# A graph network whose loop bounds are read two to a register load

## The chip, the cores and the metric

The kernel runs on one core of a Trainium2 chip. The metric is the time of one execution on the device, in microseconds; of several runs the median is taken. Beside those runs one execution is profiled, and every number from a trace below belongs to that execution.

## The reference

There are 3125 nodes with 256 features and 50000 edges, sorted by their target `dst`. Cut to what matters:

```python
# first layer: weighted sum over the edges, then a linear map
h = segment_sum(edge_weight[:, None] * x[src], dst, 3125)
x = layernorm(x + h @ L0_W.T + L0_b)
# second layer, five times: mean over the edges, a tenth of the start, linear map, relu
x0 = out = x
for _ in range(5):
    agg = segment_sum(out[src], dst, 3125) / max(degree, 1)
    out = relu((0.1 * x0 + 0.9 * agg) @ L1_W)
x = layernorm(x + out)
```

Which edge belongs where is in the data, so it must be found out on the chip.

## The kernel before

The kernel builds the matrix of the graph densely and then multiplies with it. Nodes are cut into 25 blocks of 128 (`NB`), and each block of targets into 8 windows of 16 (`WPB`, `WIN`). The edges are cut into chunks of 128, one edge per partition. A step takes two chunks (`Q`). For a step of a window DVE makes one-hot rows: L696 marks the source's place in its block, L698 marks target and source block as one of 400 columns, L702 scales the first with the low part of the weight. ACT scales with the high part (L462) and with the low part of the second chunk (L465). PE multiplies the marks into PSUM with three matmuls of 400 columns per chunk: L884 counts edges, L887 and L890 sum weights. POOL (L363) computes the scalars with which the rows are compared. At the end of a window ACT copies both banks out (L474, L477) and DVE the rest of the weights (L684).

Each window has one first step, with row buffers of its own, and as many further steps as the data asks for: a loop whose two bounds are registers (L256, L257 in `all_steps`). In this data 132 further steps are run in 94 of the 201 windows. The bounds for all windows are computed once by DVE into two small tables of 16-bit numbers, `bounds` (for each block 8 ends of loops and 8 first chunks) and `first_bounds`. PE, DVE, ACT and POOL each run this program by themselves and each read the bounds of a block into their own registers at the block's start (L247 in `load_block`), the first window's in `load_first` (L239, L240). POOL reads the first chunks too, hence 16 registers a block where the others read 8.

The order of the work is written out by hand for each engine. Block 0 is run alone; blocks 1 to 22 in a loop of 11 turns with two blocks each (L941 on PE, L732 on DVE, L511 on ACT); blocks 23 and 24 in a loop of their own. In the loop the first layer's product for the block before is mixed in between the windows: PE transposes the weights (L900), ACT copies them (L486), PE multiplies them with the node values (L910), DVE adds the product (L710). PE runs a window one ahead of the copies of ACT.

Before a window's first step PE clears both banks with a matmul of one column each (L877), with `start=True`; all other matmuls of the window then have `start=False` and add up. After the window stage (from about 890 us) come the layer normalization and the five layers of L975 matmuls.

Of the kernel before, what the change touches and what calls it, by code (L numbers as in the profile page):

```python
# [4 lines left out]
def gnn_resnorm_kernel(  # L5
# [22 lines left out]
    F32, F16, BF16, I32, U16 = (mybir.dt.float32, mybir.dt.float16, mybir.dt.bfloat16, mybir.dt.int32, mybir.dt.uint16)  # L28
# [5 lines left out]
    NB = -(-N // P)  # L34
    TAIL = N - (NB - 1) * P
    KC = D // P
    WIN = 16
    WPB = P // WIN
# [5 lines left out]
    NCH = 4 * NR  # L44
# [55 lines left out]
    wadj0, o = place("wadj0", (P, 2, NB, P), F16, y_end)  # L100
# [5 lines left out]
    o = key_rows[0][1]  # L106
    wadjT, o = place("wadjT", (P, 2, 2, 2, P), F16, o)

    bounds, o = place("bounds", (1, NB, 2, WPB), U16, o)
    first_bounds, o = place("first_bounds", (1, 4), U16, o)  # L110
    win_key, o = place("win_key", (P, NWP, 4), BF16, o)
    iota_lo, o = place("iota_lo", (P, P), F16, o)
    scal, o = place("scal", (P, 3, Q, 4), F32, o)
    assert o <= h_start

    w0, o = place("w0", (P, KC, D), F32, y_end)
    w0T, o = place("w0T", (P, KC, 2, D), F16, o)
    bias, o = place("bias", (P, D), F32, o)

    dst_raw, o = place("dst_raw", (P, ROW), I32, adj_start)  # L120
    src_raw, o = place("src_raw", (P, ROW), I32, o)
    wgt_raw, o = place("wgt_raw", (P, ROW), F32, o)
    src_hi, o = place("src_hi", (P, ROW), I32, o)
    src_lo, o = place("src_lo", (P, ROW), I32, o)
    dst_win, o = place("dst_win", (P, ROW), I32, o)
    key_f, o = place("key_f", (P, ROW), F32, o)
    src_lo_f, o = place("src_lo_f", (P, ROW), F32, o)
    chunk_rng, o = place("chunk_rng", (P, 2, 4), F32, o)
    ones16, o = place("ones16", (P, P), F16, o)
    rng_rows, o = place("rng_rows", (P, 2, 4, P), F16, o)  # L130
    chunk_no, o = place("chunk_no", (P, 2, 4, NR), F32, o)
    win_no, o = place("win_no", (P, 2), F32, o)
    active, o = place("active", (P, 2, NCH), F32, o)
    cand, o = place("cand", (P, 2, NCH), F32, o)
    win_rng, o = place("win_rng", (P, 2, 2), F32, o)
    win_rng16, o = place("win_rng16", (P, 2, 2), F16, o)
# [9 lines left out]
    o = shared  # L146
# [86 lines left out]

    def window_registers(eng, name):

        return [eng.alloc_register(f"{name}{i}") for i in range(1 + 2 * WPB)]

    def load_first(eng, regs):
        eng.load(regs[WPB - 1:WPB + 1], first_bounds[0:1, 0:2])  # L239
        eng.load(regs[2 * WPB:2 * WPB + 1], first_bounds[0:1, 2:3])  # L240
        return (eng.snap(regs[WPB - 1], min_val=0, max_val=MOST), eng.snap(regs[WPB], min_val=0, max_val=MOST),
                eng.snap(regs[2 * WPB], min_val=0, max_val=NCH))

    def load_block(eng, regs, d, chunks=False):
        eng.reg_mov(regs[0], regs[WPB])
        n = 2 if chunks else 1
        eng.load(regs[1:1 + n * WPB], bounds[0:1, bass.ds(d, 1), 0:n, :].rearrange("o d m w -> o (d m w)"))  # L247
        ends = [eng.snap(regs[i], min_val=0, max_val=MOST) for i in range(WPB + 1)]
        first = [eng.snap(regs[1 + WPB + i], min_val=0, max_val=NCH) if chunks else None for i in range(WPB)]
        return [(ends[i], ends[i + 1], first[i]) for i in range(WPB)]  # L250

    def all_steps(eng, pair, side, window, one_step):
# [7 lines left out]
    with nc.Block() as block:  # L260
# [566 lines left out]
        def _(pe):  # L827
# [43 lines left out]
            def window_products(w, pair, side, window):  # L871

                pe.wait_ge(cnt_copied, w + 1)
                pe.wait_ge(wgt_copied, w + 1)

                for bank in (CNT + side, WGT + side):
                    nc.tensor.matmul(ps[:, bank, NB * WIN:NB * WIN + 1], identh[:], identh[:, 0:1],  # L877
                                     start=True, stop=True, skip_group_check=True)

                def one_step(s, before, this, step):  # L880
                    for q in range(Q):
                        keys = key_rows[s][:, q].rearrange("p b j -> p (b j)")
                        pe.wait_ge(key_made[s][q], this)
                        nc.tensor.matmul(ps[:, CNT + side, 0:NB * WIN], lo_rows[s][:, q, 0, :], keys,  # L884
                                         start=False, stop=True, skip_group_check=True)
                        pe.wait_ge(wh_made[s][q], this)
                        nc.tensor.matmul(ps[:, WGT + side, 0:NB * WIN], lo_rows[s][:, q, 1, :], keys,  # L887
                                         start=False, stop=True, skip_group_check=True)
                        pe.wait_ge(wl_made[s][q], this)
                        nc.tensor.matmul(ps[:, WGT + side, 0:NB * WIN], lo_rows[s][:, q, 2, :], keys,  # L890
                                         start=False, stop=True, skip_group_check=True).then_inc(rows_used[s][q], 1)

                all_steps(pe, pair, side, window, one_step)
# [120 lines left out]
```

## Time and profile before

| What | us |
|---|---|
| Median of three runs | 1759.55 (1756.76 to 1764.29) |
| The profiled execution | 1762.26 |
| Its span, first to last instruction | 1760.5 |
| PE busy | 1555.5 |
| DVE busy | 923.0 |
| ACT busy | 804.4 |
| POOL busy | 199.2 |
| L975, the five layers' matmuls | 731.3 busy |
| L884, L887, L890 together | 706.6 busy |

Busy time of matmuls counts each from start to modelled end, and they overlap; so it says more than the work of the array. Instructions that only move registers, branch or load registers don't count as busy at all. They run on the sequencer of an engine (written PEq or PEldq, DVEq, ACTq, POOLq), and where they hold an engine up the views call it "issue" or name the sequencer. The granted clock is given as a share of the full one: 1.00 is 2.4 GHz, 0.50 is 1.2 GHz, a mean between them is a mixture.

### The profile page before, as it was taken

Reading aid. Unit: us, or ns where it says so; the run is one execution under the profiler, and the core shown is the slowest. Engines: PE = TensorE matmul, PEld = TensorE weight load, DVE = VectorE, ACT = ScalarE, POOL = GpSimd, SP = SyncE. Lnnn points to the kernel's source line nnn. Section 1 sums busy time; section 2 is a strip of 40 time slices with the busy share of each in tenths; the row PEclk is TensorE's granted clock in tenths of the full one; section 3 lists DMA queues with packets and bytes.
Section 4 is the critical chain, followed back from the end, with each engine's and each line's share of the span. In section 5 each row is a group of like instructions: output and inputs, shape, how many; then the busy total and the mean of one; then the engine's idle time right before and its main releaser. Section 6 shows DMA issues by size and latency. Waiting matters only on the chain.

```text
span 1760.5 us, 46492 instructions
## 1 busy us (share of the span) xinstructions
PE 1555.5 (88%) x13011; PEld 1203.9 (68%) x13012; DVE 923.0 (52%) x3136; ACT 804.4 (46%) x2168; POOL 199.2 (11%) x736
## 2 busy tenths in 40 slices
PE   0677889989888988888866999999999999999997
PEld 0423456656565665666445888888888888888886
DVE  3556789878788887887664222222222222222433
ACT  0357779878788887887654111111111111111000
POOL 1422222222111111111033000000000000000000
PEclk9999999999999999999788999999999999999999
DMA  2000000000000000000013000000000000002002
GB/s 95 1 1 1 1 2 0 1 1 0 1 1 1 1 1 1 1 1 1 1 52 119 22 21 21 19 21 21 21 21 19 19 21 21 21 18 99 22 25 77
DMA packets 29895, 34.85 MB, mean 20 GB/s; under 512 B 2648, under 2 KB 28741, under 8 KB 29672
## 3 DMA queue, kind: packets, MB, share of 16 engines
q1 hardware_dynamic: 29800, 33.88, 5.9%
q14 instruction: 72, 0.59, 0.1%
q8 instruction: 23, 0.38, 0.1%
HBM read 24.12 MB, written 9.75 MB: 19 GB/s over the span
## 4 chain that ended last, share of the span: by engine, by line
PE 77%; DVE 8%; issue 6%; ACT 3%; DVEq 2%; DMA 1%; POOLq 1%; SPq 1%; POOL 0%; ACTq 0%
PE ps L975 40%; PE ps L910 10%; PE ps L400 6%; PE ps L884 5%; PE ps L887 5%; PE ps L890 5%; PE ps L900 4%; PE ps L389 2%; DVE lo_rows L696 1%; DVEq L247 1%; DVE h L710 1%; DMA wgt_raw<-in_edge_weight 1%; DVE key_rows L698 1%; ACT lo_rows L462 1%; ACT wadj L474 1%
## 5 line engine op out<-in xcount | busy, mean ns | idle before, releaser
L975 PE MATMUL ps<-z,adj 128*128 128x256 f16 x6250 | 731.3, 273 | 3.4 <-DVE z L800 2.1
L975 PEld LDWEIGHTS ps<-z,adj 128*128 (+1 forms) x6250 | 609.6, 98 | 90.0 <-issue 4.8
L462 ACT ACTIVATE lo_rows<-lo_rows,scal 128x128 f16<-128x128 f16 x666 | 239.8, 400 | 81.1 <-DVE lo_rows L696 81.0
L884 PE MATMUL ps<-key_rows,lo_rows 128*128 128x400 f16 x666 | 235.0, 353 | 27.3 <-DVE key_rows L698 24.9
L910 PE MATMUL ps<-y,wadjT 128*128 (+1 forms) x1875 | 242.8, 277 | 4.3 <-ACT wadjT L486 2.3
L887 PE MATMUL ps<-key_rows,lo_rows 128*128 128x400 f16 x666 | 235.7, 354 | 2.6 <-ACT lo_rows L462 2.0
L890 PE MATMUL ps<-key_rows,lo_rows 128*128 128x400 f16 x666 | 235.9, 354 | 1.9 <-DVE lo_rows L702 1.0
L696 DVE TENSOR_SCALAR lo_rows<-iota_lo,scal 128x128 f16<-128x128 f16 x666 | 165.7, 249 | 109.7 <-issue 55.5
L910 PEld LDWEIGHTS ps<-y,wadjT 128*128 128x128 f16 x1875 | 182.1, 99 | 53.8 <-ACT wadjT L486 8.9
L363 POOL TENSOR_TENSOR scal<-tab,win_key 128x4 f32 (+1 forms) x666 | 144.9, 219 | 651.2 <-ACT lo_rows L462 273.6
L710 DVE TENSOR_TENSOR h<-ps,h 128x512 f32<-128x512 f32 (+1 forms) x325 | 203.6, 661 | 16.1 <-PE ps L910 15.8
L698 DVE TENSOR_SCALAR key_rows<-iota_key,scal 128x400 f16<-128x400 f16 x666 | 210.9, 317 | 0.5 <-issue 0.5
L427 DVE TENSOR_TENSOR z<-ps,z 128x256 f32 (+1 forms) x126 | 53.5, 425 | 258.5 <-ACT z L423 258.0
L486 ACT ACTIVATE wadjT<-ps 128x512 f16<-128x512 f16 (+1 forms) x325 | 172.2, 576 | 16.5 <-PE ps L900 16.3
L417 DVE TENSOR_TENSOR outT<-ps,outT 128x256 f16<-128x256 f32 x151 | 63.6, 421 | 199.3 <-ACT outT L410 199.3
L900 PE MATMUL ps<-identh,wadj 128*128 128x128 f16 x1250 | 103.3, 222 | 54.5 <-issue 51.8
L423 ACT ACTIVATE z<-ps 128x256 f32 (+1 forms) x126 | 48.2, 383 | 218.4 <-PE ps L400 218.4
L684 DVE TENSOR_TENSOR wadj<-ps,wadj 128x400 f16<-128x400 f32 x200 | 114.1, 570 | 59.0 <-ACT wadj L474 56.2
L565 ACT ACTIVATE outb<-pre 128x256 f32<-128x256 f32 x100 | 41.6, 416 | 210.3 <-DVE pre L794 210.3
L474 ACT ACTIVATE wadj<-ps 128x400 f16<-128x400 f32 x200 | 100.2, 501 | 74.5 <-PE ps L890 67.5
L900 PEld LDWEIGHTS ps<-identh,wadj 128*128 128x128 f16 x1250 | 85.8, 99 | 68.5 <-issue 63.9
L465 ACT ACTIVATE lo_rows<-lo_rows,scal 128x128 f16<-128x128 f16 x333 | 131.0, 393 | 0.0
(117 smaller groups left out, 1111.0 us busy)
## 6 DMA issues: line engine op xcount, KB each, us to landing
base_ring<-base_scratch SPq DMA_DIRECT2D x125, 128.0 KB, 2.0
x_scratch<-h SPq DMA_DIRECT2D x5, 640.0 KB, 2.9
base_scratch<-base_ring SPq DMA_DIRECT2D x25, 128.0 KB, 1.7
h<-x_scratch SPq DMA_DIRECT2D x1, 3200.0 KB, 11.3
h<-in_x SPq DMA_DIRECT2D x1, 3072.0 KB
result<-h SPq DMA_DIRECT2D x4, 640.0 KB
result<-h SPq DMA_DIRECT2D x1, 512.0 KB
w<-in_L_gnn_W SPq DMA_DIRECT2D x1, 256.0 KB, 10.7
```

Source lines behind the costliest of these rows:

```text
L363: nc.gpsimd.tensor_tensor(out=scal[:, s, q, :], in0=tab[:, chunk + q, :], in1=win_key[:, w, :], op=ALU.subtract).then_inc(scal_ready[s][q], 1)
L462: nc.scalar.activation(rows[:, q, 1, :], rows[:, q, 0, :], ACT.Copy, scale=scal[:, s, q, 2:3]).then_inc(wh_made[s][q], 1)
L486: nc.scalar.activation(wadjT[:, q % 2, 0:n], trh[q % 2][:, 0:n], ACT.Copy).then_inc(wadjT_copied, 1)
L696: nc.vector.tensor_scalar(rows[:, q, 0, :], iota_lo[:], scal[:, s, q, 1:2], None, ALU.is_equal).then_inc(lo_made[s][q], 1)
L698: nc.vector.tensor_scalar(key_rows[s][:, q], iota_key[:], scal[:, s, q, 0:1], None, ALU.is_equal).then_inc(key_made[s][q], 1)
L710: nc.vector.tensor_tensor(out=h[:, 2 * q:2 * q + n, :], in0=ps[:, L0B + q % 2, 0:n * D].rearrange("p (b c) -> p b c", c=D), in1=h[:, 2 * q ...
L884: nc.tensor.matmul(ps[:, CNT + side, 0:NB * WIN], lo_rows[s][:, q, 0, :], keys, start=False, stop=True, skip_group_check=True)
L887: nc.tensor.matmul(ps[:, WGT + side, 0:NB * WIN], lo_rows[s][:, q, 1, :], keys, start=False, stop=True, skip_group_check=True)
L890: nc.tensor.matmul(ps[:, WGT + side, 0:NB * WIN], lo_rows[s][:, q, 2, :], keys, start=False, stop=True, skip_group_check=True).then_inc(ro ...
L900: last = nc.tensor.transpose(trh[q % 2][:, b % 2, half, :], wadj[slot][:, half, b, :], identh[:])
L910: last = nc.tensor.matmul(to, wadjT[:, q % 2, b % 2, a, :], y[:, y_at(d) + c, :], start=(n == 0), stop=(n == 2))
L975: last = nc.tensor.matmul(ps[:, AGG + j, 0:width], adj[:, it * G + j, b, :], z[:, (1 - parity) * NB + b, half * D:half * D + width], start ...
```

## The change

Both tables are read as 32-bit words, two bounds in one. A block's load takes 4 registers in place of 8, on POOL 8 in place of 16. The two halves of a word are made by `halves`, which masks one and shifts and masks the other. The pair of one-column matmuls is gone; instead the window's first matmul into each bank has `start=True`.

```diff
     def window_registers(eng, name):
-        return [eng.alloc_register(f"{name}{i}") for i in range(1 + 2 * WPB)]
+        return [eng.alloc_register(f"{name}{i}") for i in range(1 + WPB)]
+
+    def halves(eng, word, most):
+        return [eng.snap(x.with_bounds(min_val=0, max_val=most)) for x in
+                (eng.snap(word) & 0xFFFF, (eng.snap(word) >> 16) & 0xFFFF)]
 
     def load_first(eng, regs):
-        eng.load(regs[WPB - 1:WPB + 1], first_bounds[0:1, 0:2])
-        eng.load(regs[2 * WPB:2 * WPB + 1], first_bounds[0:1, 2:3])
-        return (eng.snap(regs[WPB - 1], min_val=0, max_val=MOST), eng.snap(regs[WPB], min_val=0, max_val=MOST),
-                eng.snap(regs[2 * WPB], min_val=0, max_val=NCH))
+        words = first_bounds[:].bitcast(I32)
+        eng.load(regs[WPB // 2:WPB // 2 + 1], words[0:1, 0:1])
+        eng.load(regs[WPB:WPB + 1], words[0:1, 1:2])
+        start_, end = halves(eng, regs[WPB // 2], MOST)
+        return start_, end, halves(eng, regs[WPB], NCH)[0]
 
     def load_block(eng, regs, d, chunks=False):
-        eng.reg_mov(regs[0], regs[WPB])
+        eng.reg_mov(regs[0], regs[WPB // 2])
         n = 2 if chunks else 1
-        eng.load(regs[1:1 + n * WPB], bounds[0:1, bass.ds(d, 1), 0:n, :].rearrange("o d m w -> o (d m w)"))
-        ends = [eng.snap(regs[i], min_val=0, max_val=MOST) for i in range(WPB + 1)]
-        first = [eng.snap(regs[1 + WPB + i], min_val=0, max_val=NCH) if chunks else None for i in range(WPB)]
+        words = bounds[:].rearrange("o d m w -> o (d m w)").bitcast(I32).rearrange("o (d m w) -> o d m w", m=2, w=WPB // 2)
+        eng.load(regs[1:1 + n * WPB // 2], words[0:1, bass.ds(d, 1), 0:n, :].rearrange("o d m w -> o (d m w)"))
+        ends = [x for reg in regs[0:1 + WPB // 2] for x in halves(eng, reg, MOST)][1:]
+        first = ([x for reg in regs[1 + WPB // 2:1 + WPB] for x in halves(eng, reg, NCH)] if chunks else [None] * WPB)
         return [(ends[i], ends[i + 1], first[i]) for i in range(WPB)]
...
-                for bank in (CNT + side, WGT + side):
-                    nc.tensor.matmul(ps[:, bank, NB * WIN:NB * WIN + 1], identh[:], identh[:, 0:1],
-                                     start=True, stop=True, skip_group_check=True)
-
                 def one_step(s, before, this, step):
                     for q in range(Q):
                         keys = key_rows[s][:, q].rearrange("p b j -> p (b j)")
+                        first = step is None and q == 0
                         pe.wait_ge(key_made[s][q], this)
                         nc.tensor.matmul(ps[:, CNT + side, 0:NB * WIN], lo_rows[s][:, q, 0, :], keys,
-                                         start=False, stop=True, skip_group_check=True)
+                                         start=first, stop=True, skip_group_check=True)
                         pe.wait_ge(wh_made[s][q], this)
                         nc.tensor.matmul(ps[:, WGT + side, 0:NB * WIN], lo_rows[s][:, q, 1, :], keys,
-                                         start=False, stop=True, skip_group_check=True)
+                                         start=first, stop=True, skip_group_check=True)
```

Lines behind the first part move down by 7, those behind the pair by 4: L247 becomes L254, L256 and L257 become L263 and L264, L884, L887 and L890 become L888, L891 and L894, L900 and L910 become L904 and L914.

The order of PE's instructions in the loop, from the start of a window's matmuls to the branch that decides whether it has further steps, before (the names with a number are row buffers; ISA is a group of register operations in one instruction):

```order
L873 REGISTER_ALU
L877 MATMUL ps<-identh 128x1 [waits wgt_copied,cnt_copied]
L877 MATMUL ps<-identh 128x1
L883 REGISTER_ALU
L884 MATMUL ps<-key_rows_56,lo_rows_55 128x400 [waits key_made_even0]
L887 MATMUL ps<-key_rows_56,lo_rows_55 128x400 [waits wh_made_even0]
L890 MATMUL ps<-key_rows_56,lo_rows_55 128x400 [waits wl_made_even0]
L884 MATMUL ps<-key_rows_56,lo_rows_55 128x400 [waits key_made_even1]
L887 MATMUL ps<-key_rows_56,lo_rows_55 128x400 [waits wh_made_even1]
L890 MATMUL ps<-key_rows_56,lo_rows_55 128x400 [waits wl_made_even1]
L256 COMPARE_AND_BRANCH
```

The same window of PE in the changed kernel:

```order
L880 REGISTER_ALU
L887 REGISTER_ALU [waits wgt_copied,cnt_copied]
L888 MATMUL ps<-key_rows_56,lo_rows_55 128x400 [waits key_made_even0]
L891 MATMUL ps<-key_rows_56,lo_rows_55 128x400 [waits wh_made_even0]
L894 MATMUL ps<-key_rows_56,lo_rows_55 128x400 [waits wl_made_even0]
L888 MATMUL ps<-key_rows_56,lo_rows_55 128x400 [waits key_made_even1]
L891 MATMUL ps<-key_rows_56,lo_rows_55 128x400 [waits wh_made_even1]
L894 MATMUL ps<-key_rows_56,lo_rows_55 128x400 [waits wl_made_even1]
L263 REGISTER_ALU x2
L263 COMPARE_AND_BRANCH
```

The pair is gone, and two register operations stand ahead of the branch, behind the wait for the last rows. Over the 8 windows of a block they are 3, 2, 1, 2, 1, 2, 1 and 2, on each of the four engines.

On ACT the same place, the end of a window's first step, reads before:

```order
L462 ACTIVATE lo_rows_55<-lo_rows_55,scal 128x128 [waits lo_made_even0]
L462 ACTIVATE lo_rows_55<-lo_rows_55,scal 128x128 [waits lo_made_even1]
L465 ACTIVATE lo_rows_55<-lo_rows_55,scal 128x128
L256 COMPARE_AND_BRANCH
L257 UNCONDITIONAL_BRANCH
L257 ISA
```

and now:

```order
L469 ACTIVATE lo_rows_55<-lo_rows_55,scal 128x128 [waits lo_made_even1]
L472 ACTIVATE lo_rows_55<-lo_rows_55,scal 128x128
L263 REGISTER_ALU x2
L263 COMPARE_AND_BRANCH
L264 UNCONDITIONAL_BRANCH
L264 ISA
```

So the body of a loop grows on ACT, DVE and POOL. Counted from the first load of a turn to its jump back, ACT's loop of two blocks goes from 326 to 354 instructions and DVE's from 375 to 403; PE's goes from 637 to 633.

## Rows read from the trace of the kernel before

**Rows 1.** The page: its first line, and the instruction queue (packets, MB, share).

```profile
span 1760.5 us, 46492 instructions
PE 1555.5 (88%) x13011; PEld 1203.9 (68%) x13012; DVE 923.0 (52%) x3136; ACT 804.4 (46%) x2168; POOL 199.2 (11%) x736
...
q14 instruction: 72, 0.59, 0.1%
```

**Rows 2.** Busy time by stretches: stretch, length, each engine's us (count), clock, DMA, GB/s.

```profile
130.00:800.00 670.00, 588.64 (x4719) 395.38 (x4719) 537.39 (x1900) 546.96 (x1497) 128.08 (x582) 0.95 0.00 1
```

**Rows 3.** The chain of waits, 648.5 to 657 us: start, us, what.

```profile
653.17 0.03 PE ps L877 x2
...
653.39 0.17 PE ps L887
...
654.24 1.31 PE ps L910 x12
...
655.99 0.03 PE ps L877 x2
```

**Rows 4.** Waits, 177 to 822 us: waiting <- waited for: us, times, longest.

```profile
PE ps L900 <- issue: 51.8, 22, 2.8
```

**Rows 5.** The chain of waits, 474 to 486 us (second block of a turn).

```profile
475.95 2.37 issue
...
479.88 0.34 PE ps L887
```

**Rows 6.** The chain of waits, 501.5 to 511 us (first block of a turn).

```profile
504.12 2.10 issue
...
506.36 1.83 DVEq L247
...
508.84 0.33 DVE key_rows L698
```

**Rows 7.** Line 247, the load of a block's bounds: ns min/median/max, starts, forms.

```profile
L247 POOLq TENSOR_LOAD <-bounds x25: 3571/3575/3592, 114.7 to 847.7; - x25
L247 DVEq TENSOR_LOAD <-bounds x25: 1825/1832/1837, 115.0 to 867.5; - x25
...
L247 PEldq TENSOR_LOAD <-bounds x25: 1917/1920/1935, 116.2 to 866.9; - x25
```

**Rows 8.** Line 239, the load of two registers for the first window.

```profile
L239 POOLq TENSOR_LOAD <-first_bounds x1: 709/709/709, 86.2 to 86.2; - x1
...
L239 DVEq TENSOR_LOAD <-first_bounds x1: 752/752/752, 88.5 to 88.5; - x1
L239 PEldq TENSOR_LOAD <-first_bounds x1: 710/710/710, 89.0 to 89.0; - x1
```

**Rows 9.** The chain of waits, 112 to 120 us (start of block 0).

```profile
114.67 3.59 POOLq L247
```

**Rows 10.** Stretches behind pauses: length, PE busy (count), granted clock, DMA, GB/s.

```profile
475.90:482.50 6.60, 4.24 (x21) 0.74 0.00 0
504.60:511.60 7.00, 3.02 (x14) 0.61 0.00 1
534.90:541.50 6.60, 4.47 (x39) 1.00 0.00 0
```

**Rows 11.** Line 257 on PE's sequencer: an operation and the branch behind it.

```profile
L257 PEldq ALU_OP x132: 36/36/42, 91.9 to 797.4; - x132
L257 PEldq COMPARE_BRANCH x132: 67/67/343, 92.0 to 797.5; - x132
```

**Rows 12.** Lines 465, 256 and 910 in the steady window at 653 us.

```profile
L465 ACT ACTIVATE lo_rows<-lo_rows,scal x1: 393/393/393, 652.9 to 652.9; 128x128 f16<-128x128 f16 x1
...
L256 PEldq COMPARE_BRANCH x1: 208/208/208, 653.3 to 653.3; - x1
...
L910 PEld LDWEIGHTS ps<-y,wadjT x3: 98/98/98, 653.9 to 654.2; 128*128 128x128 f16 x3
```

**Rows 13.** Line 732 on DVE, 500 to 510 us: the jump and the instruction behind it.

```profile
L732 DVEq COMPARE_BRANCH x1: 72/72/72, 503.2 to 503.2; - x1
L732 DVEq FUSED_REGOPS x1: 105/105/105, 506.2 to 506.2; - x1
```

## The prediction

> **What bounds the kernel now.** I read the page first: one execution spans 1760.5 us, and the engine with the most work is PE [rows 1]. The change touches only the window stage, from about 88 to 890 us, so the view by stretches came next. From 130 to 800 us PE shows 589 us of 670, DVE 537 and ACT 547 [rows 2]: three engines close to full, so no engine alone sets that stage. The chain of waits says how they share it. In the middle of a block it runs on PE without a break: from one pair of one-column matmuls to the next pair 2.82 us pass, of which twelve L910 matmuls take 1.31 us, and a 400-column matmul takes 0.17 us [rows 3]. Here PE is the bound.
>
> At the edges of the 25 blocks PE stops. The view of waits puts 51.8 us in 22 pauses down to PE's own sequencer [rows 4]. Two kinds are to be seen. At the second block of each turn of the two-block loop the chain holds 2.37 us of "issue" on PE, which is its load of the bounds, and afterwards a matmul takes 0.34 us [rows 5]. At the first block of a turn (after the loop's jump) the chain passes to DVE: 2.10 us of issue, 1.83 us of its load, then L698, for whose rows PE waits [rows 6]. There is one load per block on each of four engines: 3.58 us on POOL, 1.83 on DVE, 1.92 on PE [rows 7].
>
> **The loads.** The short load of two registers shows 709, 752 and 710 ns on POOL, DVE and PE [rows 8]. Against eight registers that is 202 ns for each register more on PE and 180 on DVE; against POOL's sixteen it is 205. With half the registers PE's load would come to 1.11 us (0.81 less), DVE's to 1.11 (0.72 less), POOL's to 1.94 (1.64 less). That a register of 32 bits costs what one of 16 bits does is in no row. The bounds are no gain (time goes by bytes) and these figures; I take these, since the rows scale with the registers and leave a fixed part of some 0.3 us.
>
> Second blocks of a turn, 11 of them: PE's own load is what ends last. From its 0.81 us goes what the last window's two new register operations cost ahead of it, 0.1 us each by the distance of the two rows of L257 [rows 11]. 0.6 x 11 = 6.7 us.
>
> First blocks of a turn, 10, and two later blocks where the chain also shows DVE's load: 0.72 x 12 = 8.6 us. PE's own shorter load lies beside this.
>
> The first two blocks wait for POOL's load of 3.59 us [rows 9]; 1.64 x 2 = 3.3 us.
>
> **The clock.** In the stretch after a pause of PE the granted clock is 0.74 at 475.9 us and 0.61 at 504.6, but 1.00 at 534.9 [rows 10]. A mean under 1 there is a piece of 3.4 us at the lower of the two levels: of the 11 second blocks 7 show it and 4 don't, and all 10 first blocks do (0.61 to 0.86). Ahead of each fall PE had stood still for 2.4 us or more. The price is in the chain: a matmul at 0.34 us in place of 0.17 [rows 3, 5], at most half of 3.4 us, and I take 1.6. In a second block the pause shrinks from 2.4 to about 1.7 us. The same pause of 2.4 us now sometimes costs the clock and sometimes not, so it lies near the edge; I take it that at 1.7 us none of the seven falls is left: 1.6 x 7 = 11.2 us. Bounds: nothing, and 16 us more if the ten first blocks recovered too. They should not, for there PE stands still twice within 4.6 us, with four L900 matmuls between, and 3.8 us of it remain.
>
> **The pair of one-column matmuls.** It goes 201 times. The chain gives it 0.03 us [rows 3], and 0.06 with the gap behind it. In some 170 windows on the PE chain that is 5 to 10 us if nothing else holds PE.
>
> **The register operations.** That is what speaks against it. The word's halves are not split at the block's start but where a window needs them: one to three operations ahead of each window's compare-and-branch, 14 a block and engine, on PE at 0.1 us each. On DVE and ACT they lie under operations already queued. On PE they don't lie free. In the steady window at 653 us ACT's L465 ends at 653.29, PE's branch starts at 653.3 and takes 0.21, and L910's weight load runs from 653.9 [rows 12]. So the branch waits for the last rows, and two more register instructions of PE follow it: the slack up to L910 is about 0.1 us. One operation fits, two cost 0.1, and the saving of the pair is eaten first. Windows without further steps (some 80 in the PE-paced stretch) lose 0.07 us on average, +5; those with further steps have more slack and keep most of the pair's gain, -3. Together +2 us. Bounds: -9 (all hidden) and +33 (all 350 exposed, less the pair). On POOL four or five operations a window are added, in the first two blocks ahead of the row that DVE waits for: +2 us, bounds 0 and +5.
>
> **Code that is fetched again.** DVE's jump at the end of a turn starts at 503.2 us and its next instruction at 506.2, 3 us later [rows 13], ten times. ACT makes the same jump without that gap. Counted in the order of instructions, DVE's loop has 375 rows and ACT's 326; the change makes them 403 and 354. ACT may begin to stall as DVE does. Its stall would lie beside DVE's, which covers it, unless the two fetches queue up. I put +5 us for it, bounds 0 and +30. A sign is the count of packets on the instruction queue, now 72 [rows 1]: five more a turn, near 120, if ACT fetches. The Trainium skill (Advanced Engine Details and Errata, ISA Cache) says that an engine other than PE keeps two lines of 256 instructions. By that rule a loop of 375 could sit in them and one of 354 too, if their ends lie well, so ACT would gain nothing and lose nothing; the trace's gap on DVE shows that the size alone doesn't decide.
>
> **The sum** is made against the profiled execution, 1762.3 us (the span and 1.8 around it): -6.7 - 8.6 - 3.3 - 11.2 + 2 + 2 + 5 = -20.8, so 1741.5. That execution is 2.7 us above the median of the three runs, 1759.55; for the median I predict 1739 us.
>
> **Rivals.**
> - *More comes free.* The first blocks' clock recovers too in most turns and PE hides the register operations: -16 and -7, 1716 us. For it: PE's second pause there depends on DVE, which gets faster. Against: both pauses together stay above what costs the clock now.
> - *Only the loads shrink, and the clock stays.* The pauses of 1.7 us still cost the lower clock, and PE's register operations cost 0.1 us in the windows without further steps: 1739 + 11 + 3 = 1753 us. For it: the falls come also where only part of a pause lies before them. Against: the four of eleven at full clock after the same pause.
> - *ACT's stall is queued with DVE's.* Then DVE resumes 3 us later in ten turns, 30 in place of 5: 1764 us. Against: a stall of ACT alone has nothing late behind it, since L462 there waits for DVE's L696 anyway.
> - *PE's sequencer becomes the bound* (the other side). Its place is the stretch between ACT's last row and L910, its price 0.1 us for each of 350 operations, with no slack: +33 in place of +2, hence 1770 us. It decides from the point at which some 60% of them are exposed, where the gain of 21 us is gone. For it: the slack read above is only about 0.1 us. Against: half of the windows have one operation, and those at a block's start lie under DVE's work.
>
> **How the numbers follow.** The forecast has 0.55, more for free 0.13, loads without the clock 0.13, ACT's stall 0.08, PE's sequencer 0.11. A change of 0.5% (8.8 us) is what can be told from none here. Faster than 1750.8 are the forecast and the first rival, 0.68 together; within 0.5% the second and third, 0.21; slower the last, 0.11. The forecast's own range is 1728 to 1750. For 8 in 10 it reaches to 1718 below and 1762 above.
>
> **What would show it.** L254's loads: 1.11 us on PE and DVE, 1.94 on POOL. PE's pause ahead of L904 in second blocks 1.7 us, with a granted clock of 1.00 behind it in at least 9 of 11. The first blocks keep theirs below 0.9. The steady window at 2.8 to 2.9 us, with a wait for issue ahead of L914 in windows with two operations. The instruction queue's packets near 120. The prediction is wrong if the loads don't shrink, if the clock after a shorter pause still falls, or if the steady window goes past 2.95 us.

## The result

The changed kernel takes 1712.4 us (median of 4 runs, 1711.9 to 1713.7) beside 1758.2 us for the kernel before (4 runs, three of them those of the table of before). The ratio is 0.973, 95% interval 0.9707 to 0.9754: 43 to 52 us less. The prediction said 1739 us with a range of 1718 to 1762. The direction was right, the size was not, and the range missed the time by 6 us.

The page after, its first line, the engines and the instruction queue, against [rows 1]:

```profile
span 1710.5 us, 47401 instructions
PE 1529.5 (89%) x12609; PEld 1178.4 (69%) x12610; DVE 922.1 (54%) x3136; ACT 802.2 (47%) x2168; POOL 200.8 (12%) x736
...
q14 instruction: 123, 1.01, 0.2%
```

DVE, ACT and POOL do the work that they did. The instruction queue brings 123 packets in place of 72. PE's own pauses tell most. The view of waits after, 172 to 775 us, is to be set beside [rows 4]:

```profile
PE ps L904 <- issue: 18.8, 22, 1.4
PE ps L888 <- DVE key_rows L705: 12.5, 18, 1.5
```

The same 22 pauses now hold 18.8 us in place of 51.8, which is 1.5 us less in each. The load of a block's bounds, one line of the program, shows why; it answers to [rows 7], where the same loads took 3575 ns (POOL), 1832 (DVE) and 1920 (PE):

```profile
L254 POOLq TENSOR_LOAD <-bounds x25: 567/570/587, 112.6 to 801.2; - x25
L254 DVEq TENSOR_LOAD <-bounds x25: 341/345/370, 113.0 to 818.9; - x25
L254 ACTq TENSOR_LOAD <-bounds x25: 304/311/324, 113.2 to 817.6; - x25
L254 PEldq TENSOR_LOAD <-bounds x25: 329/333/348, 114.1 to 818.4; - x25
```

Half the registers, but a fifth of the time on DVE and a sixth on PE and POOL. At a second block of a turn, the place of [rows 5], the chain of waits after reads:

```profile
451.12 0.99 issue
452.12 0.39 PE ps L904 x4
452.51 0.17 PE ps L888
452.69 0.27 PE ps L891
```

The pause is 0.99 us where it was 2.37, and the matmuls behind it take 0.17 us and not 0.34. The stretch behind this pause and the one behind a first block's, against [rows 10]:

```profile
451.50:458.00 6.50, 5.48 (x41) 3.19 (x42) 5.21 (x23) 5.98 (x17) 1.36 (x6) 1.00 0.01 3
...
478.00:485.00 7.00, 5.47 (x31) 3.02 (x31) 3.89 (x17) 4.41 (x12) 1.08 (x4) 0.76 0.01 2
```

At the first block of a turn, the place of [rows 6], DVE's load is no longer a large piece, but the wait ahead of it is still there:

```profile
476.55 1.86 issue
478.41 0.10 DVEq L739
...
478.55 0.35 DVEq L254
```

From one load of PE to the next the length of each block can be read, and so where the time went. A half-clock block is one in which the records of the granted clock have a piece at the lower level. A first block of a turn is followed by the second; after ten of the eleven turns the loop jumps back.

| us, from the starts of PE's loads | before | after | less |
|---|---|---|---|
| start of block 0 | 116.2 | 114.1 | 2.1 |
| blocks 0 and 1 | 106.9 | 99.1 | 7.8 |
| 11 second blocks of a turn (half clock in) | 320.5 (7) | 298.6 (0) | 21.9 |
| 10 first blocks of a turn (half clock in) | 287.8 (10) | 274.3 (9) | 13.5 |
| block 23 | 35.6 | 32.3 | 3.3 |

Block 1, the first of the first turn, has no jump ahead of it and stands in the second row. The last second block is block 22; it runs up to the load behind the loop, so it holds what is left of the products as well. The lines of the table make 48.6 of the 50.0 us between the two profiled executions. The first line says little: kernels with the same loads on all engines start block 0 anywhere from 113.9 (e10 below) to 115.8 us (e11).

### The profile page after: what moved, and what is told of

It is laid out like the page before. It is cut to its first block, busy times and chain, and to the rows that moved or that the text cites. A ratio compares the mean times of both kernels' runs of the same rounds, so it can differ in the third digit from the quotient of the medians.

```text
span 1710.5 us, 47401 instructions
## 1 busy us (share of the span) xinstructions
PE 1529.5 (89%) x12609; PEld 1178.4 (69%) x12610; DVE 922.1 (54%) x3136; ACT 802.2 (47%) x2168; POOL 200.8 (12%) x736
## 3 DMA queue, kind: packets, MB, share of 16 engines
q14 instruction: 123, 1.01, 0.2%
## 4 chain that ended last, share of the span: by engine, by line
PE 77%; DVE 8%; issue 7%; ACT 4%; DMA 1%; DVEq 1%; ACTq 1%; SPq 1%; POOLq 1%; POOL 0%
PE ps L979 41%; PE ps L914 10%; PE ps L407 6%; PE ps L891 5%; PE ps L888 5%; PE ps L894 5%; PE ps L904 4%; PE ps L396 2%; DVE lo_rows L703 1%; DVE h L717 1%; ACT lo_rows L469 1%; DVE key_rows L705 1%; DMA wgt_raw<-in_edge_weight 1%; ACT wadj L481 1%; DVE lo_rows L709 1%
## 5 line engine op out<-in xcount | busy, mean ns | idle before, releaser
L888 PE MATMUL ps<-key_rows,lo_rows 128*128 128x400 f16 x666 | 228.0, 342 | 48.0 <-DVE key_rows L705 45.1
L914 PE MATMUL ps<-y,wadjT 128*128 (+1 forms) x1875 | 240.9, 275 | 8.8 <-ACT wadjT L493 7.2
L891 PE MATMUL ps<-key_rows,lo_rows 128*128 128x400 f16 x666 | 228.2, 343 | 5.7 <-ACT lo_rows L469 4.5
L894 PE MATMUL ps<-key_rows,lo_rows 128*128 128x400 f16 x666 | 228.0, 342 | 1.1
L914 PEld LDWEIGHTS ps<-y,wadjT 128*128 128x128 f16 x1875 | 179.1, 99 | 60.8 <-ACT wadjT L493 14.7
L888 PEld LDWEIGHTS ps<-key_rows,lo_rows 128*128 128x128 f16 x666 | 65.9, 99 | 111.1 <-DVE key_rows L705 52.2
L407 PE MATMUL ps<-w1s,outT 128*128 128x256 f16 x756 | 109.1, 283 | 15.9 <-DVE z L434 13.0
```

Of the source, the lines that this page charges most:

```text
L407: last = nc.tensor.matmul(ps[:, ZB + j % 2, 0:D], outT[:, j % 2, a, k, :], weights[:, k, b, :], start=(n == 0), stop=(n == 3 * KC - 1))
L914: last = nc.tensor.matmul(to, wadjT[:, q % 2, b % 2, a, :], y[:, y_at(d) + c, :], start=(n == 0), stop=(n == 2))
```

## The experiments

Fourteen kernels ran. Each ratio is against runs of the kernel before on the same chip, so I compare ratios: a difference of 0.001 is 1.8 us, and a ratio is known to about 0.0025.

### What each part is worth

**The pair put back** (from the kernel after), and **the pair alone removed** (from the kernel before).

```diff
 # e1: the kernel after, and
+                for bank in (CNT + side, WGT + side):
+                    nc.tensor.matmul(ps[:, bank, NB * WIN:NB * WIN + 1], identh[:], identh[:, 0:1],
+                                     start=True, stop=True, skip_group_check=True)
-                        first = step is None and q == 0
+                        first = False
 # e2: the kernel before, with those edits turned round
```

> The kernel after, with the pair of one-column matmuls put back ahead of each window (and the window's first two matmuls adding to the bank again). Theory (the reads of the bounds carry the gain): the pair cost about 0.03 us of each window on the chain, so 1712 + 177 x 0.03 = 1718 us at most, and 1712 at least. Rival (the pair is worth 0.1 us or more of each window, since it also holds two weight loads in the stream): 1712 + 177 x 0.1 = 1730 us.

> The kernel before, with only the pair removed; bounds are read one by one as 16-bit values. Theory (the reads carry the gain): 1752 to 1758 us, loads of 1.8 to 3.6 us as before and half clock in about 7 of 11 second blocks. Rival (the pair carries 18 us or more): 1740 us. Rival (the clock recovers because the pair went, not because of the pause): second blocks at full clock with the long loads, 1745 us.

Measured: e1 1718.05 us, ratio 0.9759 (0.9733 to 0.9785); e2 1752.5 us, ratio 0.9954 (0.9938 to 0.9971). The pair is worth 5 us by the one, which is inside the uncertainty of two ratios, and 8 us by the other, which isn't. Most of the gain is in the reads, and with the pair gone but the long loads kept the second blocks still show half clock in 6 of 11: the rival on the clock falls. The steady window of e2 runs from one group of twelve matmuls to the next in 2.77 us, against 2.82 in [rows 3]:

```profile
650.11 1.31 PE ps L907 x12
...
652.88 1.31 PE ps L907 x12
```

That is 0.05 us a window, and most windows agree. From 180 to 790 us there are 54 windows without further steps behind a group of twelve product matmuls; from the start of that group to the start of the next, 38 of them take 2.82 us before, and 33 take 2.77 in e2.

**One bound in each 32-bit word.** As many registers as before the change, but of 32-bit words, and one masking operation each.

```diff
-    bounds, o = place("bounds", (1, NB, 2, WPB), U16, o)
+    bounds, o = place("bounds", (1, NB, 2, WPB), I32, o)
     ...
-        ends = [eng.snap(regs[i], min_val=0, max_val=MOST) for i in range(WPB + 1)]
+        ends = [eng.snap((eng.snap(regs[i]) & 0xFFFF).with_bounds(min_val=0, max_val=MOST)) for i in range(WPB + 1)]
```

> The pair gone, the bound tables in 32-bit words with one bound each: an engine reads 8 words (GpSimd 16) into as many registers as before the change, and masks each with one operation where the changed kernel has four per word. Theory (a load's price goes by the width of the value, 0.06 us a 32-bit word plus 0.1): 0.57 us on PE, ACT and DVE, 1.05 us on POOL, and a time of 1710 to 1718 us. Rival (it goes by the number of registers, 0.2 us each): loads of 1.7 to 1.9 us and 3.5 us, and a time of 1745 to 1755 us.

Measured: 1713.3 us, ratio 0.9739 (0.9716 to 0.9762), no different from the kernel after. Its loads:

```profile
L249 POOLq TENSOR_LOAD <-bounds x25: 1054/1057/1070, 114.2 to 799.1; - x25
L249 DVEq TENSOR_LOAD <-bounds x25: 593/600/616, 114.6 to 816.9; - x25
...
L249 PEldq TENSOR_LOAD <-bounds x25: 588/592/613, 115.7 to 816.4; - x25
```

So the number of registers does not set the price: eight took 1.92 us before. Two bounds in a word give no time over one in a word that could be told from none; what gives is to read words of 32 bits.

**The price of a load by itself.** Twenty loads on VectorE and on TensorE each, added to the kernel after (one run, 1765.0 us).

```diff
+        for n in (1, 2, 4, 8, 16):
+            for _ in range(2):
+                eng.load(regs[0:n], flat.bitcast(I32)[0:1, 0:n])
+        for n in (1, 2, 4, 8, 16):
+            for _ in range(2):
+                eng.load(regs[0:n], flat[0:1, 0:n])
```

> The kernel after with 20 loads of registers ahead of the window stage on VectorE and on TensorE each: twice 1, 2, 4, 8 and 16 words of 32 bits, then twice 1, 2, 4, 8 and 16 values of 16 bits, all from one partition. Its time is that of the loads added and of no interest. Theory (the price goes by the kind of value: about 0.1 us and 0.06 us a 32-bit word, 0.2 us a 16-bit one): 16 words 1.05 us, 8 words 0.57, 8 values of 16 bits 1.8, 16 of them 3.5 us. Rival (the price goes by the number of registers, and the short loads of the changed kernel are short for another reason, such as the place of the row): 8 words as long as 8 values of 16 bits.

PE's loads of 32-bit words (line 249), in the order of the program: the very first of one word, the second of one word, then 2, 4, 8 and 16 words:

```profile
L249 PEldq TENSOR_LOAD <-bounds x1: 492/492/492, 77.9 to 77.9; - x1
L249 PEldq TENSOR_LOAD <-bounds x1: 312/312/312, 78.6 to 78.6; - x1
L249 PEldq TENSOR_LOAD <-bounds x2: 531/542/552, 79.1 to 79.8; - x2
L249 PEldq TENSOR_LOAD <-bounds x2: 332/333/334, 80.4 to 80.9; - x2
L249 PEldq TENSOR_LOAD <-bounds x2: 589/590/592, 81.4 to 82.1; - x2
L249 PEldq TENSOR_LOAD <-bounds x2: 1101/1101/1101, 82.9 to 84.1; - x2
```

And its loads of 16-bit values (line 253), of 2, 8 and 16 values:

```profile
L253 PEldq TENSOR_LOAD <-bounds x2: 520/524/528, 86.3 to 86.9; - x2
...
L253 PEldq TENSOR_LOAD <-bounds x2: 1917/1919/1921, 89.9 to 92.0; - x2
L253 PEldq TENSOR_LOAD <-bounds x2: 3782/3784/3787, 94.0 to 98.0; - x2
```

The 16-bit values cost 0.23 us each, from 2 up to 16, a little over the 0.2 expected. The 32-bit words don't cost 0.06 us each: two of them take 0.54 us, and four take 0.33. They go by fours as far as tried: 4, 8 and 16 words are one, two and four steps of 0.26 us, with a fixed 0.08. Two words cost what two 16-bit values do (0.54 and 0.52). Other counts, such as 3 or 6 words, were not tried. My theory of a price per word falls in that part; the values that it had for 8 and 16 words came out since both are multiples of four. The very first load of an engine is also 0.18 us longer than its repeat on PE and 0.25 on DVE (573 and 319 ns). With the engine's first load behind it, the first 16-bit load of the probe is at most 0.03 us longer than the second (301 and 284 ns on PE).

### Which engine's read is on the path

Each of these is the kernel after with one engine reading 16-bit values as before. The reads of the others, and the pair, are those of the kernel after. ScalarE's read was not tried alone.

```diff
-            regs = window_registers(pe, "pe_window")
+            regs = [pe.alloc_register(f"pe_window{i}") for i in range(1 + 2 * WPB)]
-                windows = load_block(pe, regs, d)
+                windows = load_block16(pe, regs, d)      # eight 16-bit values, as before
```

> The kernel after, but TensorE alone reads its bounds as eight 16-bit values, as before. Theory (TensorE's own read is the pause of the second blocks, and that pause brings the half clock): its load 1.9 us, 11 x 1.6 = 18 us more and half clock again in about 7 of 11 second blocks at 1.2 us each, 1735 to 1740 us. Rival (the loads of VectorE and GpSimd end last, TensorE's lies beside them): within 4 us of 1712, full clock in the second blocks.

> The kernel after, but VectorE alone reads its bounds as eight 16-bit values, as before. Theory (VectorE's own read delays the first rows of a block, in first blocks above all, where it comes behind the instruction stall): its load back at 1.83 us, 1.5 us more in each of 10 first blocks and a part of it in second ones: 1725 to 1735 us. Rival (VectorE's read lies beside the other engines' waits): within 4 us of 1712.

> The kernel after, but GpSimd alone reads its sixteen bounds of a block as 16-bit values, as before (3.58 us in place of 0.57). Theory (TensorE's read was worth 13 us and VectorE's 28, which with the pair's 6 is the whole gain; GpSimd, busy for a fifth of the window stage, reads a block ahead of the others): within 4 us of 1712. Rival (GpSimd's scalars come late at each block's start, and its 3 us are on the path of 10 blocks): 1725 to 1740 us.

Measured: e4 (PE) 1725.7 us, ratio 0.9809 (0.9779 to 0.9839); e5 (DVE) 1740.5 us, ratio 0.9881 (0.9862 to 0.99); e13 (POOL) 1720.5 us, ratio 0.978 (0.9752 to 0.9808). Against the ratio of 0.973 of the kernel after, that is 14, 27 and 9 us. Neither band of e4 has its 14 us (the theory wanted 23 to 28, the rival under 4), and the 27 us of e5 lie above its theory's 13 to 23. The block lengths say where:

| us more than after | blocks 0, 1 | second blocks (half clock in) | first blocks (half clock in) |
|---|---|---|---|
| e4, PE | 1.2 | 15.3 (5 of 11) | -2.6 (9) |
| e5, DVE | 3.5 | 3.5 (0 of 11) | 16.5 (10) |
| e13, POOL | 7.7 | 1.8 (0 of 11) | -4.4 (5) |

Each read ends last mainly at one kind of place. PE's does in second blocks, and of the three it alone brings their half clock back, in 5 of 11. The waits of e4, 172 to 790 us:

```profile
PE ps L918 <- issue: 31.3, 13, 2.8
PE ps L918 <- DVE wadj L705: 22.8, 10, 2.4
```

and the stretch behind one of its pauses:

```profile
455.50:462.00 6.50, 4.14 (x19) 1.98 (x18) 3.43 (x17) 3.14 (x9) 1.18 (x5) 0.76 0.01 3
```

DVE's read is on the path in first blocks, as the chain of e5 at such a place shows (line 268 is the 16-bit load); the load's 1.83 us stands behind the wait of 2.01, not beside it:

```profile
490.94 2.01 issue
492.94 0.10 DVEq L753
...
493.08 1.83 DVEq L268
```

POOL's read is on the path of the first two blocks. The chain of e13 at the start of block 0, where [rows 9] stood:

```profile
112.40 3.59 POOLq L268
```

The rival of e13 (all ten blocks) falls, and so does its theory that the read is worth under 4 us: it had left out the first two blocks, which the prediction had in its sum.

**VectorE's words alone**: the kernel before, and of the change only DVE's reads.

> The kernel before, and of the change only VectorE's reads in 32-bit words; the pair and the other engines' 16-bit reads stay. Theory (VectorE's read is on the path of the first blocks by itself): 20 to 28 us less than before, 1731 to 1740 us. Rival (the reads of VectorE and TensorE cover each other, so that one alone gives little): 1750 to 1757 us.

Measured: 1733.9 us, ratio 0.985 (0.9822 to 0.9878), 26 us less than before, 18.6 of them in first blocks. The theory holds: DVE's part is worth the same with and without the others. The parts added (5 or 8 for the pair, 14, 27, 9) make 55 to 58 us where all together give 48. Each part has an uncertainty of several us, so whether some of it is counted twice stays open.

### The stall at the jump

DVE's stall at its jump was in the profile before [rows 13] and stays after; ACT now has one too. Line 518, ACT's two-block loop, at 420 us, in the kernel after:

```profile
L518 ACTq COMPARE_BRANCH  x1: 58/58/58, 420.8 to 420.8; - x1
L518 ACTq FUSED_REGOPS  x1: 71/71/71, 423.4 to 423.4; - x1
```

By the page a packet of the instruction queue is 8.2 KB (1.01 MB over 123). The Trainium skill (Perfetto Trace Analysis, The 4-stage abstract model) says that instructions are 64 bytes; with that figure, as an estimate, a packet holds 128 of them. No run here shows the size of an instruction itself.

**Loops moved.** Waits on semaphores that are there already stand ahead of an engine's first long wait, so that only the place of its loop in the stream changes.

```diff
+            for i in range(148):                      # e8 too; 156 in e9
+                act.wait_ge((rows_made, edges_split)[i % 2], 1)
             act.wait_ge(w0_turned, 1)
...
+            for i in range(184):                      # e6 and e8, with VectorE reading 16-bit values
+                dve.wait_ge((raw_cleared, tail_cleared)[i % 2], 1)
             dve.wait_ge(edges_in, 6 * 16)
```

> As the kernel in which VectorE alone reads 16-bit values, and 184 waits on semaphores that are already there (92 instructions) stand ahead of VectorE's first long wait, so that its two-block loop begins at another place of its instruction stream. Theory (the stall of 2.8 to 3.0 us at VectorE's jump back is a re-fetch, because the loop's last rows call in one 8 KB line too many, and it is on the path of the first blocks): no VectorE packets in the steady loop, a jump of 0.3 us, and 10 x 2 to 2.9 = 20 to 29 us less than the same kernel without them. Rival (the stall is the price of the jump or of the load's address and not of the fetch): no change. Rival (it is off the path): the stall goes, and less than 5 us with it.

> The kernel after, with 148 waits on semaphores that are already there (75 instructions) ahead of ScalarE's first long wait, so that its two-block loop begins at another place of its stream. Theory (ScalarE's new re-fetch of 2.4 to 2.7 us came because the loop's end moved into the last part of its fourth 8 KB line; it lies beside VectorE's stall of the same turn, which is longer): its jump back to 0.3 us, instruction packets from 123 to about 73, and the time within 5 us of 1712. Rival (the stalls of the two engines come one behind the other): 10 x 1.5 to 2.5 = 15 to 25 us less.

> The kernel in which VectorE alone reads 16-bit values, with both engines' loops moved. Theory (with VectorE's stall gone, ScalarE's of 2.4 to 2.7 us ends last in part): no refetch in the steady loop on either engine, first blocks at full clock, and 5 to 15 us less than with VectorE's loop moved alone, some 1690 us. Rival (ScalarE's stall is always hidden): the same time as with VectorE's alone.

Measured: e6 1739.4 us, ratio 0.9884 (0.986 to 0.9907), with 123 packets beside the 122 of e5: no change, and DVE's gap behind its jump is 2.7 to 3.0 us as before. So e6 doesn't decide between its theory and its first rival, since the move left the stall where it was. e7 1734.9 us, ratio 0.9849 (0.9831 to 0.9868): 21 us slower than the kernel after, where both theories had it equal or faster. e8 1747.2 us, ratio 0.9922 (0.9903 to 0.9942), 7 us over e6. None of the three theories held, and e7 and e8 came out slower where they were to be equal or faster. The trace of e7 says why. ACT's jump (line 521) and the instruction behind the loop's first (line 251):

```profile
L521 ACTq COMPARE_BRANCH  x1: 57/57/57, 242.8 to 242.8; - x1
L521 ACTq FUSED_REGOPS  x1: 59/59/59, 245.4 to 245.4; - x1
...
L251 ACTq FUSED_REGOPS  x1: 63/63/63, 247.5 to 247.5; - x1
```

ACT waits twice: 2.6 us at the jump, and 2.0 us more after a single instruction. I read that as the loop's first instruction standing at the very end of a packet, moved there by the 75 added ones. The double wait cost 23.0 us in ten first blocks, 2.3 each, with nothing in the second ones: ACT's stall is on the path as soon as it is longer than DVE's. In e8 the same double wait cost only 7 us; there DVE's own stall is followed by its 16-bit load of 1.83 us, which would cover most of it.

From that reading the next kernel could be worked out: with four instructions more the loop's first instructions all fall into the next packet.

> The kernel after with 156 waits on semaphores that are already there (79 instructions) ahead of ScalarE's first long wait; with 148 of them (75 instructions) ScalarE stalled twice at its jump, once at the jump and once right behind the loop's first instruction, and the kernel took 22 us more than without. Theory (a line of 8 KB, 128 instructions, begins right behind that first instruction; four more put the loop's start at the head of a line, and its 357 rows then end before the next line is called for): no second stall, no re-fetch on ScalarE at all, packets near 75, and 1705 to 1714 us, since VectorE's stall of the same turn stays. Rival (the waits ahead cost the 22 us themselves, or the place doesn't matter): 1734 us again. Rival (ScalarE always re-fetches in this kernel): one stall of 2.4 us, packets near 125, 1710 to 1716 us.

Measured: 1710.65 us, ratio 0.9711 (0.9679 to 0.9743). The page and ACT's jump of e9:

```profile
q14 instruction: 74, 0.61, 0.1%
```

```profile
L521 ACTq COMPARE_BRANCH  x1: 58/58/58, 423.7 to 423.7; - x1
L521 ACTq FUSED_REGOPS  x1: 71/71/71, 423.9 to 423.9; - x1
```

The theory holds, and the rival in which the added waits themselves cost the time falls: 79 added instructions are 24 us faster than 75. ACT's loop of some 355 instructions is not fetched again at this place and is at two others. The re-fetch of ACT that the change brought had cost little: 3 us by the ratios (0.973 against 0.9711, inside their uncertainty) and 0.4 us by the ten first blocks (274.3 and 273.9 us), since DVE's stall lies beside it.

**No jump at all.** The loop of one engine is written out, all eleven turns.

```diff
-            with dve.Fori(0, LAG // 2) as two:
+            for two in range(LAG // 2):
# e11: the same for ScalarE
```

> The kernel after with VectorE's two-block loop written out ten times, so that VectorE has no jump back; the other engines keep their loops. Theory (VectorE's jump back calls for a line that it has to wait 2 us for, and that is on the path of each first block): its pause of 2.8 to 3.0 us goes in ten turns, ScalarE's of 2.4 to 2.7 us of the same turns is then the one that ends last, 5 to 15 us less: 1697 to 1707 us. Rival (lines are then fetched at each crossing, and each fetch is waited for): 29 crossings with waits, slower than 1712. Rival (VectorE's stall lies beside other waits): 1710 to 1714 us.

> The kernel after with VectorE's and ScalarE's two-block loops both written out ten times. Theory (the two stalls lie beside each other, and first blocks are 2 to 3 us longer than second ones because of them): no pause over 1 us of either at a block's start, full clock in most first blocks, 10 x 2 to 3 = 20 to 30 us less than 1712: 1682 to 1692 us. Rival (first blocks are longer for another reason, such as GpSimd's work): 1705 to 1714 us.

Measured: e10 1709.7 us, ratio 0.9714 (0.9684 to 0.9744), 3 us less than after, inside the uncertainty and less than the 5 to 15 of the theory; in the profiled execution its first blocks are 7 us shorter. The chain of e10 at a first block now passes through ACT's jump, line 518, with the wait ahead of it:

```profile
472.15 1.29 issue
473.44 0.07 ACTq L518
```

e11 1686.4 us, ratio 0.958 (0.9549 to 0.961): 26 us less than the kernel after and 73 less than before, in the middle of what was expected. Its first blocks take 247.7 us in place of 274.3, the second ones 298.7 as in the kernel after, and no block of the 21 shows half clock. The stretch behind a first block's start, to set beside the one at 0.76 above:

```profile
470.00:477.00 7.00, 5.44 (x43) 3.17 (x42) 5.87 (x25) 6.05 (x17) 1.44 (x7) 1.00 0.00 1
```

Packets are 76, since nothing is fetched again at a jump. With DVE alone written out ACT's stall takes its place; with both, the stall is gone. Writing out also drops register operations (507 instructions fewer in e10, 1124 in e11, of 47401), which no run separates from the stalls; that e10 with 507 fewer gains at most a few us speaks for the stalls. A kernel with ACT's loop moved as in e9 and DVE's alone written out would tell, and wasn't run. This version beats both kernels.

## Why the prediction was right and wrong

*The mechanism.* Right. The three places (second blocks by PE's load, first ones by DVE's, the first two by POOL's) are the ones that e4, e5 and e13 show. Of the four terms of the gain, those of DVE's and POOL's loads were too small by what follows, PE's came near by luck, and the clock's held.

*The loads: the step that failed.* "With half the registers PE's load would come to 1.11 us (0.81 less), DVE's to 1.11 (0.72 less), POOL's to 1.94 (1.64 less)." They came to 0.333, 0.345 and 0.570. The prediction named both bounds, time by bytes (no gain) and time by registers, and took the second. The truth lay outside both, since a load of 32-bit words goes by fours. No row of the kernel before had a 32-bit load. The range should have held a load that vanishes (1.9 us on PE, 3.6 on POOL); it had none. The fixed part was misread besides: the 0.71 us of [rows 8] on PE was for the engine's first load, where two 16-bit values behind other loads take 0.52 (the row above). So a 16-bit register costs 0.23 us and the fixed part is under 0.1, not 0.20 and some 0.3.

*Second blocks.* Forecast 6.7 + 11.2 = 17.9 us from the load and the clock. Measured 21.9 with the pair, and 15.3 by e4 for the load alone. The clock was called right: none of 11 at half clock. Here the larger saving of the load (1.59 us, not 0.81) changed little. In the six second blocks of e4 that kept the full clock, a load of 1.92 us makes the block only 0.3 to 1.0 us longer (0.65 in the mean): behind the load the kernel after has, in blocks 4 and 6, pauses of 0.4 us for ACT's rows and 0.2 of issue that e4 hasn't. In the five where the clock falls too it is 2.3 us. So the load's term of 6.7 us came out right (0.65 x 11 = 7.2) though the load was mis-sized by half, which is luck; the price of a fall, 1.6 us, was read rightly (2.3 less 0.65), and with it the clock's term for the seven falls that went.

*First blocks.* Forecast 8.6 for twelve blocks, less 5 for ACT's code. Measured 13.5 for ten, and 16.5 to 18.6 by e5 and e14 for DVE's load alone. Here the load is serial: it saves 1.49 us each and not 0.72. This term is short by 8 us, and e5 has another 7 us outside the ten first blocks, of which the forecast held two blocks' worth.

*The first two blocks.* Forecast 3.3 less 2 for POOL's operations. Measured 7.8. POOL's load is 3.0 us shorter, not 1.64, in each, and e13 gives 7.7 for it. Short by 6 us.

*The pair and the register operations.* Forecast a net loss of 2 us on PE: "the slack up to L910 is about 0.1 us. One operation fits, two cost 0.1". This step failed as well. The windows without further steps, which were to lose 0.07 us each, take 2.77 us after (36 of 59), as in e2, which has no pair and no register operations; with the pair put back and the operations kept (e1) they take 2.82 (45 of 59), as before. Windows with one further step go from 3.84 (32 of 47) to 3.79 (34 of 47). So in a steady window of either kind both operations are hidden and the pair's 0.05 us is gained whole. The first two rows here frame a window with a further step, the last two one without:

```profile
438.59 1.31 PE ps L914 x12
...
442.38 1.31 PE ps L914 x12
...
445.15 0.87 PE ps L914 x8
```

The foretold wait for issue ahead of L914 is in 2 windows with 0.6 us in all, before and after. What the operations may cost lies in a few windows near a block's start, such as this one, with a pause between the last L894 and the products:

```profile
613.59 0.21 issue
613.80 1.47 PE ps L914 x12
```

Nine windows near a block's start have a pause of 0.2 to 0.3 us there after; before, seven have one of under 0.1 us. As an estimate from these the operations cost PE some 1.5 us, 0.17 in each of nine windows. The steady window at 2.77 us also lies under the 2.8 to 2.9 of the forecast. The rival in which PE's sequencer becomes the bound fell. POOL's two us for the same operations were not measured by themselves.

*ACT's fetch.* Right in its sign (123 packets, near 120 foretold) and in its cover by DVE's stall: 5 us forecast, 3 or less measured. But a price of the size of the upper bound, 30 us, is real in another way: the double wait of e7 costs 21 us, and four instructions more take 24 away again. The prediction weighed a rule of the Trainium skill (Advanced Engine Details and Errata, ISA Cache), two lines of 256 instructions. The trace doesn't show such lines: the packets here are 8.2 KB, by the estimate above 128 instructions. That ACT's loop of some 355 instructions stays in at one place and not at two others would agree with a store of a few pieces of that size; how many, and when the next is called, no run shows. DVE's loop is fetched again at its jump at each place tried.

*First blocks' clock.* "The first blocks keep theirs below 0.9": 9 of 10 have a piece at half clock, as foretold, and the stretch shown has 0.76.

*The miss together.* The forecast for the median is 27 us too slow. By the experiments some 8 us of it are DVE's load in first blocks, 4 POOL's load (7.7 against 3.3), 7 to 10 the pair with PE's register operations (a gain of 5 to 8 in place of a loss of 2), and 2 to 5 ACT's fetch; PE's load and clock together were forecast 3 us too large. The rest is within the uncertainty of these parts.

## What to carry to other kernels

Read loop bounds from SBUF as 32-bit words in groups of four, one bound to a word: a block's eight bounds cost PE 0.59 us in place of 1.92, and packing two into a word (0.33 us) made the kernel no faster. Where a load scales by the number of values in one width, another width is unknown, and the range must reach to a load that costs nothing. Look for a jump with a gap of 2 to 3 us behind it: if a loop's code is fetched again each turn, writing it out, or moving it by a few instructions, can be worth half as much as the change itself (26 us beside 46 here), and with two engines stalled side by side neither alone shows it.

## What the runs showed that I had not expected

- A load of 4 registers of 32 bits (0.33 us) is shorter than one of 2 (0.54).
- Moving ACT's loop by 75 instructions cost 21 us; 79 cost nothing and took all its re-fetches away.
- VectorE and ScalarE with no jump gave 26 us, VectorE alone 3 and ScalarE's stall taken away alone 3, both inside the uncertainty. The nine falls of the clock in first blocks went with the stalls.
- The register operations ahead of the branch, forecast as a loss, are hidden in the steady windows: 2.77 us with and without them.
